# The front of a filter stage: exp from the decay table, first turns on GpSimd, a square on ScalarE, DMAs issued by ScalarE, weight centring behind the first sines

## What was changed

The value exp(dt A) is no longer made from a tanh with a reciprocal: column `ONE` of the decay table (power 1) is computed first and read as E; `E - 1` becomes `(E + 1) T`. The first chunk's turns are multiplied on GpSimd, which does the mixer's tables after them; the early doublings of the rotations move behind GpSimd's last expansion, and the first states behind the last row's rstd. The square of the half-angle's sine is made by ScalarE. ScalarE issues four DMAs. ScalarE's two passes over the input weight move from ahead of the first sines to behind them, and two of the four text moves ahead of the moves of the centred weight. On VectorE the rounding and the fraction of the first chunk stand further down.

```diff
@@ -304,14 +308,10 @@
         @block.sync
         def _(sp):
             sp.dma_start(ldt[:], log_dt.to_broadcast([P, TOK])).then_inc(par_in, 16)
-            for part in (RE, IM):
-                sp.dma_start(par[part], tok_a).then_inc(par_in, 16)
-            sp.dma_start(vec[:], vecs).then_inc(vec_in, 16)
+            sp.dma_start(par[IM], tok_a).then_inc(par_in, 16)
             for k in range(2):
                 for part in (RE, IM):
                     sp.dma_start(c_in_sb[part, k], tok_c[k]).then_inc(c_in, 16)
-            sp.dma_start(win[:], win_n).then_inc(win_in, 16)
-            sp.dma_start(bin_sb[:], bin_).then_inc(win_in, 16)
             for b in range(BATCH):
                 sp.dma_start(row[:, 2 * b + 1], txt[b]).then_inc(text_in[b], 16)
             sp.dma_start(b1_sb[:], b1).then_inc(ffn_in, 16)
...
@@ -349,7 +349,6 @@
                 mul(rot[:, 1, :, 1], v(PHZ_IM), t(1))
                 step(pool.memset(rot[:, 0, :, 0], 1.0))
                 step(pool.memset(rot[:, 1, :, 0], 0.0))
-                double(pool, step, rot, rotation_products, slice(0, DEPTH), 1, EARLY)
 
             def first_states():
 
...
@@ -412,6 +412,9 @@
             pool.affine_select(out=ident[:], in_=ident[:], compare_op=ALU.not_equal, fill=1.0, base=0,
                                pattern=[[-1, P]], channel_multiplier=1).then_inc(consts, 1)
             pool.wait_ge(consts, CONSTS)
+            pool.wait_ge(dve_small, R_TURNS)
+            pool.tensor_tensor(turns[:], small[:, TURN_RHO, 0:H_CHUNK].unsqueeze(2).to_broadcast([P, H_CHUNK, NJ]),
+                               powers[:].unsqueeze(1).to_broadcast([P, H_CHUNK, NJ]), ALU.mult).then_inc(turns_steps, 1)
             mixer_tables()
             for q in range(N_CHUNK):
                 tables(q)
...
@@ -428,10 +431,11 @@
                     for n in range(first, first + PER_CHUNK):
                         expand_y(n)
                         expand_x(n)
+            double(pool, step, rot, rotation_products, slice(0, DEPTH), 1, EARLY)
             double(pool, step, rot, rotation_products, slice(0, EARLY_LAYERS), EARLY, SEQ // 4)
-            first_states()
             row_rstd(0, slice(0, BATCH))
             row_rstd(1, slice(BATCH, BATCH + 1))
+            first_states()
 
         @block.vector
         def _(dve):
...
@@ -447,8 +451,7 @@
 
             def turns_of(q):
 
-                if q > 0:
-                    dve.wait_ge(trig_made, TRIGS * q)
+                dve.wait_ge(trig_made, TRIGS * q)
                 dve.tensor_tensor(turns[:], small[:, RHO, q * H_CHUNK:(q + 1) * H_CHUNK].unsqueeze(2).to_broadcast([P, H_CHUNK, NJ]),
                                   powers[:].unsqueeze(1).to_broadcast([P, H_CHUNK, NJ]), ALU.mult).then_inc(turns_steps, 1)
 
...
@@ -459,9 +462,11 @@
                 dve.scalar_tensor_tensor(turns[:], whole_turns, ROUND, turns[:], ALU.subtract, ALU.subtract).then_inc(turns_steps, 1)
 
             S = lambda k: small[:, k]
-            X, THETA, K, R, RHO, DT, EAR, T, OMT, EM1, E, S2, ER_, EI, PAR2, AR2, A2, Q, AR, TA = range(20)
+            X, THETA, K, R, RHO, DT, EAR, T, EM1, S2, TA, ER_, EI, PAR2, AR2, A2, Q, AR = range(18)
+            E = mag[:, :, ONE]
             p_im, c_ab = par[:, 1], par[:, 2:4]
             mul = lambda o, a, b: issue(dve.tensor_tensor(S(o), a, b, ALU.mult))
+            assert RHO == TURN_RHO
 
 
             dve.wait_ge(consts, CONSTS)
...
@@ -488,30 +493,23 @@
             issue(dve.tensor_scalar(S(R), S(R), PI_IN, -PI_IN, ALU.min, ALU.max))
             CLAMPED = count[0]
             assert CLAMPED == R_CLAMPED
-            settle(1)
-            turns_of(0)
+            issue(dve.reciprocal(S(Q), S(A2)))
             dve.wait_ge(act_small, 3)
-            issue(dve.tensor_scalar(S(OMT), S(T), -1.0, 1.0, ALU.mult, ALU.add))
-            dve.wait_ge(turns_steps, 1)
-            dve.tensor_scalar(whole_turns, turns[:], ROUND, None, ALU.add).then_inc(rounded, 1)
-            settle(0)
-            issue(dve.reciprocal(S(Q), S(OMT)))
-            part_of_turn(0)
-            settle(0)
-            issue(dve.scalar_tensor_tensor(S(EM1), S(T), 2.0, S(Q), ALU.mult, ALU.mult))
+            dve.wait_ge(grown, 1)
+            issue(dve.scalar_tensor_tensor(S(EM1), E, 1.0, S(T), ALU.add, ALU.mult))
             dve.tensor_scalar(center[:], ident[:], -1.0 / DIM, None, ALU.add).then_inc(center_made, 1)
-            settle(0)
-            issue(dve.tensor_scalar(S(E), S(EM1), 1.0, None, ALU.add))
-            issue(dve.reciprocal(S(Q), S(A2)))
 
             wide = lambda k: k.unsqueeze(1).to_broadcast([P, 2, TOK])
             wider = lambda k: k.unsqueeze(1).unsqueeze(3).to_broadcast([P, 2, TOK, BATCH])
             a_c, w_r, w_i = second_ps[:, 0:2], second_ps[:, 2], second_ps[:, 3]
             issue(dve.tensor_tensor(a_c, wide(S(AR)), c_ab, ALU.mult))
             issue(dve.tensor_tensor(pair[:], wide(p_im), c_ab, ALU.mult))
+            dve.wait_ge(turns_steps, 1)
+            dve.tensor_scalar(whole_turns, turns[:], ROUND, None, ALU.add).then_inc(rounded, 1)
             settle(0)
             issue(dve.tensor_tensor(S(PAR2), a_c[:, 0], pair[:, 1], ALU.add))
             issue(dve.tensor_tensor(S(AR2), a_c[:, 1], pair[:, 0], ALU.subtract))
+            part_of_turn(0)
             settle(0)
             for dst, ps, src, f in ((w_r, RE, PAR2, 2.0), (w_i, RE, AR2, 2.0), (w_r, IM, AR2, -2.0), (w_i, IM, PAR2, 2.0)):
                 issue(dve.scalar_tensor_tensor(dst[ps], small[ps, src], f, small[ps, Q], ALU.mult, ALU.mult))
...
@@ -524,13 +522,12 @@
             issue(dve.tensor_tensor(hs_ps[:, 0], first_ps[:, 0], both[:, 1], ALU.subtract))
             issue(dve.tensor_tensor(hs_ps[:, 1], first_ps[:, 1], both[:, 0], ALU.add))
 
-            dve.wait_ge(act_small, 5)
-            mul(TA, S(S2), S(S2))
-            mul(EI, S(EI), S(E))
+            dve.wait_ge(act_small, 6)
+            mul(EI, S(EI), E)
+            mul(TA, S(TA), E)
             settle(1)
-            mul(TA, S(TA), S(E))
-            settle(0)
             issue(dve.tensor_tensor(both[:], wider(S(EI)), hs_ps, ALU.mult))
+            settle(1)
             issue(dve.scalar_tensor_tensor(S(ER_), S(TA), -2.0, S(EM1), ALU.mult, ALU.add))
             settle(0)
             issue(dve.tensor_tensor(first_ps, wider(S(ER_)), hs_ps, ALU.mult))
...
@@ -541,7 +538,7 @@
             def tables(q):
                 at = slice(q * H_CHUNK, (q + 1) * H_CHUNK)
                 if q == 0:
-                    dve.wait_ge(mag_made, NJ)
+                    dve.wait_ge(mag_made, NJ - 1)
                     dve.wait_ge(g_made, 2)
                 else:
                     dve.wait_ge(xs_made, PER_CHUNK * q)
...
@@ -625,8 +626,9 @@
             act.activation(small[:, T], small[:, X], ACT.Tanh, scale=0.5).then_inc(act_small, 1)
 
 
+            act.activation(mag[:, :, ONE], small[:, X], ACT.Exp).then_inc(grown, 1)
             for j, steps in enumerate(POWERS):
-                if steps > 0:
+                if steps > 0 and j != ONE:
                     act.activation(mag[:, :, j], small[:, X], ACT.Exp, scale=float(steps)).then_inc(mag_made, 1)
 
             def round_turns(q):
...
@@ -674,22 +676,30 @@
                 act.wait_ge(bin_done, 1)
                 act.activation(bin_row[:], bin_ps, ACT.Copy).then_inc(bin_made, 1)
 
+            act.wait_ge(pool_small, 4)
+            act.activation(rate[:], ph[:, 2], ACT.Tanh)
+            act.wait_ge(dve_small, R_CLAMPED)
+            act.activation(small[:, S2], small[:, R], ACT.Sin, scale=0.5).then_inc(act_small, 1)
+            act.activation(small[:, EI], small[:, R], ACT.Sin).then_inc(act_small, 1)
+            act.wait_ge(act_small, 4)
+            act.activation(small[:, TA], small[:, S2], ACT.Square).then_inc(act_small, 1)
+            sines(0)
             act.wait_ge(win_in, 32)
             act.activation(winc[:].rearrange("p c d -> p (c d)"), win[:], ACT.Copy, scale=-1.0 / VOC, accum_out=win_mean[:]).then_inc(win_counted, 1)
             act.wait_ge(win_counted, 1)
             act.activation(win[:], win[:], ACT.Identity, bias=win_mean[:]).then_inc(win_centered, 1)
-            act.wait_ge(pool_small, 4)
-            act.activation(rate[:], ph[:, 2], ACT.Tanh)
-            act.wait_ge(dve_small, R_CLAMPED)
-            act.activation(small[:, EI], small[:, R], ACT.Sin).then_inc(act_small, 1)
-            act.activation(small[:, S2], small[:, R], ACT.Sin, scale=0.5).then_inc(act_small, 1)
-            sines(0)
+
+            def move_text(k):
+                act.wait_ge(text_turned, k + 1)
+                act.activation(xT[:, k // 2, 4 * (k % 2):4 * (k % 2) + 4], text_bank[k], ACT.Copy).then_inc(xT_moved, 1)
+
+            for k in range(2):
+                move_text(k)
             for k, bank in enumerate(winc_bank):
                 act.wait_ge(winc_done, k + 1)
                 act.activation(winc[:, 4 * k:4 * k + 4], bank, ACT.Copy).then_inc(winc_made, 1)
```

(23 more changed lines are left out.)

## The computation

```python
dt = jnp.exp(log_dt)
A = -jnp.exp(inv_A_real) + 1j * A_imag
dtA = A * dt[:, None]
Cc = Bc[None, :, :] * Cc
Cc = Cc * (jnp.exp(dtA) - 1.0) / A
ell = jnp.arange(L, dtype=jnp.float32)
V = jnp.exp(dtA[:, :, None] * ell)
K = 2.0 * jnp.einsum('chn,hnl->chl', Cc, V).real
...
h = _L0_tok_ref(...)                       # K, with the input x as C
h = jnp.concatenate([h, txt], axis=1)
h = h + _L0_attn_ref(_layernorm(h, axis=-1), ...)   # begins with x @ Win.T + bin
h = h + _L0_ffn_ref(_layernorm(h, axis=-1), ...)
```

## The kernel as it stood

| | before |
|---|---|
| time, median of 3 (lowest, highest) | 220.9 us (220.57, 221.51) |
| the profiled execution: time, span | 220.6 us, 218.8 us |
| busy in the span: TensorE, VectorE, GpSimd, ScalarE | 184.2, 142.1, 128.5, 114.7 us |
| filter stage, to the join of all engines | 71.5 us |
| granted TensorE clock, 15 to 20, 20 to 25, 25 to 30, 30 to 35 us | 1.00, 0.55, 0.50, 0.59 |
| granted clock, 35 to 50 us | 1.00 |
| VectorE's product for the first turns | 1.22 us, from 8.51 |
| each of ScalarE's four text moves | 0.60 to 0.63 us, from 22.32 on |
| GpSimd's first states | 64.56 to 66.20 us |

### Profiler output for the unedited kernel

How to read it: one execution, slowest core, us unless ns; L and a number is a source line. 1 busy time by engine, 2 the same in 40 slices (tenths; PEclk the granted TensorE clock), 3 DMA queues, 4 the chain that set the end, 5 groups by cost and what they waited for, 6 DMA issues and landing times.

```text
span 218.8 us, 3582 instructions; the slowest of 8 cores (218.1 to 218.8 us)
## 1 busy us (share of the span) xinstructions
PE 184.2 (84%) x1182; PEld 162.4 (74%) x1182; DVE 142.1 (65%) x321; ACT 114.7 (52%) x297; POOL 128.5 (59%) x211
## 2 busy tenths in 40 slices
PE   0055379889995988999999999898799999999993
PEld 0044279888995876798898898787688888788882
DVE  0899999988994666458459658387734734734502
ACT  2999676979854459888688685633210010010000
POOL 3866879999982349989989989725140050050000
PEclk9999659999999999999999999999999999999999
DMA  2796000000000740319544000000002001001102
GB/s 83 186 306 211 1 1 3 0 0 3 0 0 0 269 132 1 95 42 279 182 125 140 0 3 1 0 3 1 0 0 98 0 0 72 27 0 48 48 0 96
DMA packets 4385, 13.45 MB, mean 61 GB/s; under 512 B 912, under 2 KB 1296, under 8 KB 4112
## 3 DMA queue, kind: packets, MB, share of 16 engines
q1 hardware_dynamic: 4368, 13.24, 19.4%
HBM read 11.14 MB, written 2.10 MB: 61 GB/s over the span
## 4 chain that ended last, share of the span: by engine, by line
PE 46%; POOL 9%; issue 5%; DVE 4%; ACT 3%; POOLq 0%; DVEq 0%; ACTq 0%
PE banks L1515 24%; PE banks L1475 5%; PE banks L1487 4%; POOL rotation_products L105 3%; POOL l_rstd L1013 3%; PE banks L1546 2%; PE banks L1445 2%; PE banks L1428 2%; PE banks L1424 2%; PE banks L1532 2%; PE banks L1453 1%; ACT squares L1300 1%; PE banks L1544 1%; POOL wf L1018 1%; DVE xn L1099 1%
## 5 line engine op out<-in xcount | busy, mean ns | idle before, releaser
L737 PE MATMUL k_ps<-xs,ys 128*128 128x128 f32 (+1 forms) x256 | 32.3, 288 | 5.1 <-POOL ys L382 4.1
L1515 PE MATMUL banks<-wf,x_hi 128*128 128x512 f32 x128 | 36.3, 400 | 0.0
L737 PEld LDWEIGHTS k_ps<-xs,ys 128*128 128x128 f32 x256 | 31.5, 205 | 5.9 <-issue 5.7
L1515 PEld LDWEIGHTS banks<-wf,x_hi 128*128 128x128 f32 x128 | 23.2, 189 | 5.0
L1031 POOL TENSOR_TENSOR r_rstd<-r_ve,minus_half 128x1 f32<-128x1 f32 x4 | 2.2, 552 | 33.5 <-DVE r_ve L1200 33.5
L1515 PE MATMUL banks<-wf,x_lo 128*128 128x512 f32 x64 | 20.8, 395 | 0.0
L382 POOL TENSOR_TENSOR ys<-w_im,n 128x512 f32<-128x512 f32 x16 | 17.2, 1079 | 0.6
L1018 POOL TENSOR_TENSOR wf<-wf_raw,wf 128x472 fp32r<-128x472 f32 x14 | 17.2, 1252 | 0.5 <-POOL rot L108 0.5
L1331 ACT ACTIVATE s<-banks,b_sb 128x256 f32<-128x256 f32 x32 | 14.2, 475 | 4.5 <-PE banks L1475 4.5
L1475 PE MATMUL banks<-y2l,w 128*128 128x256 f32 x64 | 15.8, 389 | 0.8 <-ACT y2l L1322 0.4
L1300 ACT ACTIVATE squares<-banks,eps_part 128x128 f32<-128x128 f32 x36 | 13.0, 366 | 6.3 <-PE banks L1487 2.6
(11 more groups left out here) (214 smaller groups left out, 448.4 us busy)
## 6 DMA issues: line engine op xcount, KB each, us to landing
wf_raw<-in_experts SPq DMA_DIRECT2D x6, 708.0 KB, 4.7
out<-row SPq DMA_DIRECT2D x8, 256.0 KB, 2.3
w_raw<-in_experts SPq DMA_DIRECT2D x2, 708.0 KB, 4.6
row<-in_txt SPq DMA_DIRECT2D x2, 512.0 KB, 7.3
w<-in_w_t SPq DMA_DIRECT2D x1, 1024.0 KB, 10.2
w_raw<-in_w_n SPq DMA_DIRECT2D x1, 1024.0 KB, 12.4
kT<-in_row_bias SPq DMA_DIRECT2D x2, 512.0 KB, 6.7
win_sb<-in_win_n SPq DMA_DIRECT2D x1, 512.0 KB, 5.0
```

The lines of the kernel that those rows point to most:

```text
L737: mm = pe.matmul(to, y[:, r, part, h:h + 2].rearrange("p h b c -> p (h b c)"), x[:, r, h:h + heads].rearrange("p h b a -> p (h b a)"), sta ...
L1515: mm = pe.matmul(dst[:, half(h)], x, w, start=(start and k == 0), stop=(stop and k == 2))
```

## A guess before measuring

What counts is when ScalarE reaches chunk 1's rounding: 2.4 to 3.5 us, less 1.0, 0.25 and the slack, gives 0.2 to 1.3 later, say 1.0. With 1.1 at the stage's end: 2.1 us, 223.0 us, range 220.2 to 224.4.

## Measured

The edit cost 2.0% of the run time.

| | before | after |
|---|---|---|
| time, median of 4 (lowest, highest) | 220.78 us (220.57, 221.51) | 224.94 us (224.55, 226.22) |
| ratio after to before, 95% interval | | 1.0195, 1.0154 to 1.0237 |
| profiled execution: time, span of the slowest core | 220.6, 218.8 us | 225.15, 223.3 us |
| spans of the eight cores | 218.1 to 218.8 us | 220.7 to 223.3 us |

The account below looks back on a forecast made before the run.

Parts of the forecast that it names:

- The direction: Whole kernel: slower, given a chance of 0.63, against 0.22 for the same and 0.15 for faster.
- the main cause: Filter stage's front: weight passes behind the first sines expose TensorE's centring, 2.4 us at full clock, before chunk 1's rounding.
- the cost of the longer tail: Filter stage's end: GpSimd's first states, 1.6 us, now after the last row's rstd, add about 1.1 us.
- the step on the DMAs: Kernel start: the earlier DMAs give back 0.5 us.
- The delay of the rounding: ScalarE's rounding for chunk 1: 0.2 to 1.3 us later, say 1.0, and every later chunk follows.
- the slack: Ahead of chunk 1's rounding on ScalarE: 1.0 us of slack, subtracted from the delay.
- The new wait for TensorE: ScalarE ahead of chunk 1's rounding: centring of 2.4 to 3.5 us, less about 1.0 us of text moves.
- my reason for a slow centring: TensorE's centring after the sines: TensorE has idled by then; at about half clock it would take over 3 us.
- The square on ScalarE: ScalarE ahead of chunk 1's rounding: the added square takes 0.25 us.
- GpSimd's wait for the join: Filter stage's end: GpSimd waited 0.75 us for the join of all engines, 0.3 being the join itself.
- The shorter VectorE front: VectorE's first chunk: shorter work brings its first tables about 2.5 us earlier, which does not reach chunk 1.
- The strongest way to the other side: Whole kernel: centring hidden, VectorE's 2.5 us carry through, less 1.1 at the end, 219.5 us; faster had chance 0.15.

## Looking back

### Why the prediction missed

The forecast was slower by 2.1 us, 223.0 us; measured is slower by 4.2 us, 224.9, above the range. The direction, the main cause and the cost of the longer tail held. What failed is the step on the DMAs: they were to give time back, and they cost time. Costs that were not in the sum came on top: ScalarE's moves became dearer, the clock fell behind the join, and the cores drifted apart.

**The main cause, and it was named.** The step said: ScalarE's two passes over the input weight now stand behind the first sines, so TensorE's centring of that weight is no longer hidden, ScalarE reaches the rounding for chunk 1 late, and every chunk follows. With those passes (and the two text moves) put back alone the kernel took 221.51 us in place of 224.94, 3.4 us less, and ScalarE's waits for TensorE ahead of the rounding, 2.92 to 3.62 us on the eight cores, fell to 0.88 to 1.04. The same move made alone on the old kernel put the rounding 1.45 us later (time 222.06 us, with an interval that does not exclude no change).

**The step that failed: the DMAs.** The step said that DMAs issued from two engines would bring the parameters 0.5 us earlier. They came 0.4 us later on the median core and up to 1.5 us later on one. Issues and landings after the change and, in the second fence, before (DMA view of the first 12 us, slowest core: count, size in KB, median us to landing):

```profile
c_in_sb<-in_tok_c SPq DMA_DIRECT2D x4, 64.0 KB, 5.2
par<-in_tok_a ACTq DMA_DIRECT2D x1, 128.0 KB, 3.1
par<-in_tok_a SPq DMA_DIRECT2D x1, 128.0 KB, 5.4
```

```profile
par<-in_tok_a SPq DMA_DIRECT2D x2, 128.0 KB, 3.6
c_in_sb<-in_tok_c SPq DMA_DIRECT2D x4, 64.0 KB, 2.8
```

SyncE's half of the parameters now takes 5.4 us to land (4.3 to 5.4 on the eight cores) in place of 3.6 (3.2 to 3.6), beside what both engines have issued by then, and the exp needs both halves. The Trainium skill, "DMA: Bandwidth & Descriptors", section "Issuing engines are not separate DMA queues", says that DMAs of either engine run on the same 16 DMA engines and interleave; a landing that takes longer while both engines issue agrees with that. Which of the four DMAs delays it stays open. With all four back on SyncE the first exp came back to 4.84 to 5.29 us and the time to 223.89 us, 1.05 us less, most of it on the latest core. So the step is off by about 1.5 us, an estimate from the 0.5 forecast and the 1.05 measured, of the 2.1 us that the forecast missed.

**The delay of the rounding.** It was put at 0.2 to 1.3 us, say 1.0; on the median core it is 2.1 us. Of these 1.1 us too little, 0.9 are the sign of the DMAs. The rest is in ScalarE's wait, and the slack took some back.

The new wait for TensorE had been put at 1.4 to 2.5 us, from a centring of 2.4 to 3.5 us less 1.0 us of text moves. The waits grew by 2.3 us (medians, 0.9 to 3.2), inside that range though near its end. The centring takes 3.41 to 3.75 us on the eight cores. The 2.4 us came from the one core whose page I had read; on the seven others of the old kernel it takes 3.34 to 3.75 us, hidden. TensorE of another core, old kernel (timeline):

```profile
13.95 1.09 PE L774 MATMUL text_ps<-ident,row 128*128 128x128 f32 x4 [13.95 <-DMA row<-in_txt]
14.82 1.06 PE L774 MATMUL y_ps<-ident,row 128*128 128x128 f32 x4
15.68 3.62 PE L760 MATMUL k_ps<-center,win_sb 128*128 128x128 f32 x16
```

There it comes right behind other work. So my reason for a slow centring, that TensorE has idled by then (6.33 us on the slowest core), is not needed. The granted clock reads 1.00 in both stretches, while 16 instructions take 3.62 and 3.75 us and later ones of the same shape 1.90 to 2.00 us; why, no run here settles. The Trainium skill, "TensorE: Matmul & The Clock Gate", section "Seeing it yourself", warns that the clock's events in a trace have been seen to be unreliable; a record of 1.00 beside instructions that take twice as long agrees with that warning.

What the waits do not count is that the moves themselves became dearer. ScalarE in the old kernel, another core (timeline):

```profile
22.04 0.61 ACT L692 ACTIVATE xT<-text_ps 128x512 f32<-128x512 f32 x1
22.52 0.62 ACT L692 ACTIVATE xT<-y_ps 128x512 f32<-128x512 f32 x1
23.00 1.12 ACT L692 ACTIVATE xT<-k_ps 128x512 f32<-128x512 f32 x2
25.00 0.28 ACT L675 ACTIVATE bin_row<-k_ps 128x128 f32<-128x128 f32 x1 [0.88 <-PE k_ps L766]
26.57 1.03 ACT L635 ACTIVATE trig_ps<-turns 128x1024 f32<-128x1024 f32 x1 [1.29 <-DVE turns L452]
```

In a row they start 0.48 us apart though each takes 0.61; between waits each takes its 0.60 alone. For four moves that is an estimated 0.4 to 0.5 us. The square on ScalarE takes 0.2 us, as forecast, and the slack was larger than the 1.0 us of the core I had read: the rounding had waited 1.3 us for VectorE on the median core. Together: 0.4 of later parameters, 2.3 of waits, 0.4 of dearer moves and 0.2 for the square, less 1.3 of slack, make 2.0 of the measured 2.1 us.

**The end of the stage.** The step said that GpSimd's first states, put behind the last rstd, would add 1.1 us to the join. From the last rstd to the join it is 2.54 us in place of 1.40, so 1.1 us it is, but with some luck: the first states were put at 1.6 us and take 1.4 there, and GpSimd's wait for the join, put at 0.3 us where no row showed it, is 0.49, so two errors of 0.2 us cancel. What the step left out: the longer join lets TensorE idle for twice as long, 2.19 us in place of 1.05, and behind it the granted clock falls on six of the eight cores. That term stood at nothing and is 0.3 to 0.4 us. With the early doublings moved into GpSimd's idle time and the first states back ahead of the last rstd the time was 222.97 us, 2.0 us better, of which 1.1 is the join and 0.4 comes behind it.

**The shorter VectorE front.** I expected its first tables 2.5 us earlier, to no avail. They are 1.6 us earlier (21.8 for 23.4, medians), and in the changed kernel that is lost in the wait for the rounding, as forecast. Of the missing 0.9 us, 0.4 are the later parameters. The rest goes with one product on VectorE, the one that makes exp(dt A) - 1, which became 1.0 us longer. It runs beside GpSimd's product of the first turns. Both in the changed kernel (timeline, in order of time):

```profile
9.90 1.91 POOL L416 TENSOR_TENSOR turns<-small,powers 128x1024 f32<-128x1024 f32 x1 [7.65 <-DVE small L493]
```

```profile
10.66 1.31 DVE L499 SCALAR_TENSOR_TENSOR small<-decay,small 128x128 f32<-128x128 f32 x1
```

VectorE's product took 0.33 us before (at 12.85 us) and takes 1.31 now; it ends at 11.97, just behind GpSimd's product (11.81). That its new operand is a column of the decay table is not the reason: with weight passes and DMAs put back, two VectorE products that read this column while GpSimd idles take 0.68 us together (at 17.15 us on core 0), and in the changed kernel, beside a product on GpSimd, 1.68 us (at 18.47 us). That VectorE waits for GpSimd there is read from these times; no run takes GpSimd's product away.

The strongest way to the other side said that with the centring hidden the shorter front would carry through, 219.5 us. It was tested by putting weight passes and DMAs back: 220.96 us, level with before. The front is then worth 1.0 us at the rounding and 1.5 us at the last rstd, and GpSimd's tail takes 1.1 us of it back.

**What the sum lacked.** The forecast was one core's sum, and the time is that of the slowest of eight. On the median core 3.3 us were lost; the spread between the cores of one execution went from 0.7 to 2.6 us, and the slowest lay 1.5 us above the median where it had lain 0.2. With all DMAs back on SyncE it lay 0.3 above. What the three parts gave when each was undone, 3.4 us for the weight passes, 2.0 for GpSimd's tail and 1.05 for the DMAs, is more than the 4.2 us in all: the shorter front pays 1.0 to 1.5 us back, and each undoing also takes some of the spread along, how much of it was not isolated.

### What to carry to other kernels

Before work is moved on one engine, look at what another engine did with its result in the meantime: the two passes cost ScalarE the same in either place, but the 3.75 us of TensorE work that they release had been hidden behind the sines and then was waited for. A gain on one engine ahead of a wait for another also uses up the slack that would have hidden the next loss. When a sum rests on one duration, read it on more than one core. When parameters are issued from two engines, look at the landing of the later half.

### What the runs showed of the hardware that was not expected

Behind the join of all engines that ends the filter stage the granted clock fell in the changed kernel and not in the one before. TensorE's first rows behind it on the slowest core, the changed kernel and then the one before (timeline):

```profile
75.53 0.67 PE L1438 MATMUL banks<-hc,ident 128*128 128x256 f32 x2 [2.19 <-PEq L193]
...
77.00 3.38 PE L1515 MATMUL banks<-winc,kT 128*128 128x128 f32 x15
```

```profile
71.53 0.67 PE L1428 MATMUL banks<-hc,ident 128*128 128x256 f32 x2 [1.05 <-PEq L192]
...
72.91 1.95 PE L1505 MATMUL banks<-winc,kT 128*128 128x128 f32 x16
```

The stretches behind it, again the changed kernel and then the one before; columns: stretch, length, busy time and instructions of PE, PEld, DVE, ACT, POOL, granted clock, DMA share, GB/s:

```profile
76.00:77.00 1.00, 1.00 (x10) 0.96 (x9) 0.95 (x4) 0.70 (x4) 0.00 (x0) 0.90 0.00 0
77.00:78.00 1.00, 1.00 (x6) 1.00 (x6) 0.61 (x2) 0.10 (x2) 0.81 (x2) 0.50 0.26 56
78.00:79.00 1.00, 1.00 (x7) 1.00 (x6) 0.95 (x3) 0.00 (x0) 0.92 (x6) 0.50 0.79 244
```

```profile
72.00:73.00 1.00, 1.00 (x10) 0.96 (x9) 0.95 (x4) 0.70 (x4) 0.00 (x0) 1.00 0.06 6
73.00:75.00 2.00, 2.00 (x20) 2.00 (x19) 1.57 (x5) 0.11 (x2) 1.73 (x7) 1.00 0.80 198
```

TensorE had idled for 2.19 us up to the join's end, and for 1.05 us before the change. At the lower of the two levels (0.50 of full, 1.2 GHz) it gets 6 or 7 instructions into a microsecond where it got 10, and 15 instructions of the projection take 3.4 us where 16 took 1.95.

The idle time alone does not decide it. With 1.05 us the clock stayed at 1.00 behind the join on all 24 cores of three kernels (the one before, the one with only the weight passes moved, and the changed one with GpSimd's tail undone). With 2.19 us it fell on 23 of 32 cores of four kernels: on six of eight in the changed kernel, and on only three of eight with weight passes and DMAs both put back. What makes the difference between cores with the same idle time, no run here shows. The price can be read within one execution: from the join to the end the six cores of the changed kernel whose clock fell take 147.75 to 147.88 us, the other two 147.33 and 147.37.
